# A graph-attention and expert kernel: halves at the front and in the run-out, and the way of the first group's bias

### What is the reference?

```python
# attention layer on normalised x
xn = layernorm(x)
v, q, k = relu(xn @ Wv + bv), relu(xn @ Wq + bq), relu(xn @ Wk + bk)
att = softmax((q @ k.T) * adj - 9e15 * (1 - adj))
x = x + relu(att @ v @ Wo + bo)
# expert layer on normalised x: each graph takes its best 2 of 8 experts
xl = layernorm(x)
r = softmax(mean_over_nodes(xl) @ Wr + br)
r = softmax(r * scale)              # scale by the experts' capacity
w, i = softmax(top2(r)), top2_index(r)
y = sum over the two: w * (gelu(xl @ W1[i] + b1[i]) @ W2[i] + b2[i])
x = x + layernorm(y + xl) * gamma + beta
```

### What was edited?

At the front, group 0 is transposed, copied and projected for q in halves, in two banks; VectorE normalises half of group 1 as it did half of group 0; one filling matmul is taken off the start and one behind the transposed bias rows. In the run-out GpSimd finds the root for group 12 with pow, in place of ScalarE and VectorE; VectorE adds group 13's result instead of GpSimd; the last group's probabilities are transposed, copied and used in halves. In the second stage group 0's bias no longer comes by products of TensorE and an addition of VectorE, but as that of the other groups, through the scratch in DRAM, added by GpSimd after the weighted sums; its statistics move into the step of group 1. At the end the last scaling goes ahead of the last pow.

```diff
-WARM_START = 7
+WARM_START = 6
...
# sync
                 if live(g + 1):
-                    wait(sp, bias2_in[(c + 1) % 2], 16 * (i + c // 2))
+                    wait(sp, bias2_in[(c + 1) % 2], 16 * (i + (c + 1) // 2))
                     after(sp, bias2_in[(c + 1) % 2], i, 16)
                     load_bias2(g + 1, (c + 1) % 2)
...
             load_bias2(1, 1)
+            load_bias2(0, 0)
             run_steps(sp, group_step, 1, 6, GROUPS - 2, GROUPS - 3 + STORE_LAG)
...
# gpsimd
-                    normalise(g, g % 2, 0, xn_ready, G // 2 if g == 0 else 0)
+                    normalise(g, g % 2, 0, xn_ready, G // 2 if g < 2 else 0)
...
                 if s == GROUPS - 1:
                     negative_mask(s)
+                if s == GROUPS - 1:
+                    late_root_of(s % 2, CHAIN1 * (s + 2) + 1)
                 if live(g):
-                    pool.wait_ge(ln_ready, g + 6)
+                    if s == GROUPS - 1:
+                        pool.wait_ge(late_root, 1)
+                    else:
+                        pool.wait_ge(ln_ready, g + 6)
                     pool.wait_ge(xnT_in_psum, g + 1)
                     normalise(g, (g + 1) % 2, 1, xl_ready)
...
+            def late_root_of(par, aggregated):
+                pool.wait_ge(ln_chain, aggregated)
+                pool.wait_ge(half_ready, 1)
+                nc.gpsimd.tensor_scalar(var_eps[:, G:2 * G], mv[:, par, G:2 * G, 1], LN_EPS, 1.0,
+                                        ALU.add, ALU.mult).then_inc(pool_prep, 1)
+                nc.gpsimd.tensor_scalar(neg_mean[:, par, G:2 * G], mv[:, par, G:2 * G, 0], -1.0, 0.0,
+                                        ALU.mult, ALU.add).then_inc(pool_prep, 1)
+                pool.wait_ge(pool_prep, 2)
+                nc.gpsimd.tensor_tensor(rstd[:, par, G:2 * G], var_eps[:, G:2 * G], neg_half[:, :],
+                                        ALU.pow).then_inc(late_root, 1)
...
             def drain():
-                g = GROUPS - DRAIN
-                pool.wait_ge(rel_ready, g + 1)
-                nc.gpsimd.tensor_tensor(group(x_res, g), group(x_res, g), rel[:, :],
-                                        ALU.add).then_inc(x1_ready, 1)
...
                 if live(g) and not (isinstance(g, int) and g == 0):
-                    wait(pool, bias2_in[c % 2], 16 * (i + (c + 1) // 2))
+                    wait(pool, bias2_in[c % 2], 16 * (i + c // 2 + 1))
                     after(pool, bias2_in[c % 2], i, 16)
                     nc.gpsimd.tensor_tensor(group(xl_res, g), group(xl_res, g), group(b2bc, g),
                                             ALU.add).then_inc(res_ready, 1)
+                if g == 1:
+                    pool.wait_ge(bias2_in[0], 16)
+                    pool.wait_ge(z_done, G)
+                    nc.gpsimd.tensor_tensor(group(xl_res, 0), group(xl_res, 0), group(b2bc, 0),
+                                            ALU.add).then_inc(first_res_ready, 1)
...
+            scale_half(GROUPS - 2, 1, 4)
             pool.wait_ge(last_var, 1)
             nc.gpsimd.tensor_tensor(rstd[:, 1, 0:G], var_eps[:, 0:G], neg_half[:, :],
                                     ALU.pow).then_inc(last_root, 1)
-            scale_half(GROUPS - 2, 1, 4)
             add_half(GROUPS - 2, 1, 4)
...
# scalar
+            def half_probT(n):
+                cut = slice(n * GD // 2, (n + 1) * GD // 2)
+                act.wait_ge(probT_in_psum, GROUPS + n)
+                nc.scalar.activation(probT[:, cut], (b_p, b_w)[n][:, cut],
+                                     ACT.Copy).then_inc(half_probT_ready, 1)
...
                 if s == -1:
-                    keep_xnT(0)
+                    act.wait_ge(half_xnT_in_psum, 1)
+                    nc.scalar.activation(xlT_res[:, 0:GD // 2], b_t[:, 0:GD // 2], ACT.Copy
+                                         ).then_inc(half_xnT_ready, 1)
+                    act.wait_ge(xnT_in_psum, 1)
+                    nc.scalar.activation(xlT_res[:, GD // 2:GD], b_v[:, GD // 2:GD], ACT.Copy
+                                         ).then_inc(xnT_ready, 1)
...
                 if s == GROUPS - 1:
-                    guess_rstd()
                     keep_probT(s - 2)
...
                 act.wait_ge(y_in_psum, g + 2)
+                half_probT(0)
                 act.wait_ge(rden_ready, g + 2)
...
                 relu_graphs(rel, b_q, (g + 1) % 2, range(G // 2, G), half_rel_ready)
-                keep_probT(g + 2)
+                half_probT(1)
...
# vector
-                    if not chained(s):
+                    if not chained(s) or s == GROUPS - 1:
                         return
...
-                if chained(s):
+                if chained(s) and s < GROUPS - 1:
                     dve.wait_ge(ln_chain, CHAIN1 * (s + 2) + 1)
                     nc.vector.tensor_scalar(var_eps[:, lo:hi], mv[:, par, lo:hi, 1], LN_EPS, None,
                                             ALU.add).then_inc(ln_chain, 1)
...
-                if s == -2:
-                    dve.wait_ge(ln_ready, 1)
+                if -3 < s < 0:
+                    dve.wait_ge(ln_ready, s + 3)
                     for j in range(G // 2):
-                        op = nc.vector.tensor_scalar(graph(xl_res, j), graph(x_res, j),
-                                                     neg_mean[:, 0, j:j + 1], rstd[:, 0, j:j + 1],
+                        b = (s + 2) * G + j
+                        op = nc.vector.tensor_scalar(graph(xl_res, b), graph(x_res, b),
+                                                     neg_mean[:, par, j:j + 1], rstd[:, par, j:j + 1],
                                                      ALU.add, ALU.mult)
                     op.then_inc(first_xn_ready, 1)
...
                 keep_vw(g, b_v)
+                dve.wait_ge(rel_ready, g - 1)
+                nc.vector.tensor_tensor(group(x_res, g - 2), group(x_res, g - 2), rel[:, :],
+                                        ALU.add).then_inc(x1_ready, 1)
...
-            dve.wait_ge(first_res_in_psum, 1)
-            vec.tensor_tensor(group(xl_res, 0), group(xl_res, 0), b_s[:, :], ALU.add
-                              ).then_inc(first_res_ready, 1)
...
+            def first_group_stats():
+                dve.wait_ge(first_res_ready, 1)
+                for j in range(G):
+                    z_stats(j, j, 1)
+                dve.wait_ge(zstats_done, G + 1)
+                aggregate(0, 0, 1)
...
                 for j in range(G):
+                    if g == 1 and j == 2:
+                        first_group_stats()
                     if picks and 0 < j < G - 1:
                         pick(g + 1, j, at[TOP * (j - 1):])
...
# tensor
-                        keep_busy(b_p, 1)
                         pe.wait_ge(qkv_w_in, 16 * 3)
...
-                    if live(s):
+                    if s == 0 and done is q_in_psum:
+                        for n in range(2):
+                            pe.wait_ge((half_xnT_ready, xnT_ready)[n], 1)
+                            cut = slice(n * GD // 2, (n + 1) * GD // 2)
+                            op = nc.tensor.matmul(dst[:, cut], w[:, :], xlT_res[:, cut], start=True,
+                                                  stop=True)
+                        op.then_inc(done, 1)
+                    elif live(s):
...
+            def half_transposes(n):
+                pe.wait_ge(half_prob_ready, n + 1)
+                for j in range(n * G // 2, (n + 1) * G // 2):
+                    cut = slice(j * P, (j + 1) * P)
+                    op = nc.tensor.transpose((b_p, b_w)[n][:, cut], prob[:, cut], ident[:, :])
+                op.then_inc(probT_in_psum, 1)
...
-                for j in range(G):
-                    op = nc.tensor.matmul(b_s[:, j * D:(j + 1) * D],
-                                          denseT[:, j:j + 1].broadcast_to([E, P]), b2_sb[:, :],
-                                          start=True, stop=True)
-                op.then_inc(first_res_in_psum, 1)
...
-                    if isinstance(g, int) and j == 0:
-                        pe.wait_ge(first_res_ready, 1)
```

More of the change, by code:

```diff
@@ L191, in build @@
         first_xn_ready = sem("first_xn_ready")
+        half_xnT_in_psum, half_xnT_ready = sem("half_xnT_in_psum"), sem("half_xnT_ready")
         xn_ready, xnT_in_psum, xnT_ready = sem("xn_ready"), sem("xnT_in_psum"), sem("xnT_ready")
@@ L209, in build @@
         drain_stats, drain_aggr, drain_prep = sem("drain_stats"), sem("drain_aggr"), sem("drain_prep")
-        pool_prep = sem("pool_prep")
+        pool_prep, late_root = sem("pool_prep"), sem("late_root")
+        half_probT_ready = sem("half_probT_ready")
         last_xc_ready, graph_xl_ready = sem("last_xc_ready"), sem("graph_xl_ready")
@@ L222, in build @@
         h_in_psum, gelu_done, e_in_psum = sem("h_in_psum"), sem("gelu_done"), sem("e_in_psum")
-        res_ready, first_res_in_psum, first_res_ready = (
-            sem("group_res_ready"), sem("first_res_in_psum"), sem("first_res_ready"))
```

(66 more changed lines are left out.)

### What did one profiled run look like?

The page is one execution under the profiler, slowest core; times in us unless marked ns, Lnnn a source line. Parts: engine busy times, 40 slices in busy tenths (PEclk is TensorE's granted clock), DMA queues, the critical chain, the costliest instruction groups (busy, mean ns, idle before and its releaser), DMA issues.

```text
span 257.7 us, 6943 instructions
## 1 busy us (share of the span) xinstructions
PE 245.4 (95%) x1780; PEld 211.6 (82%) x1781; DVE 190.1 (74%) x809; ACT 202.8 (79%) x660; POOL 195.8 (76%) x293
## 2 busy tenths in 40 slices
PE   8999999999999999997899999999999999999990
PEld 6567777767767767786698999999999999999990
DVE  3786889999999999997563775656666565665675
ACT  2568888999989989988664667888888787888880
POOL 4585576788868868865507479989999999997774
PEclk9999999999999999999869999999999999999996
DMA  6999975000000000000011633345445453444342
GB/s 186 273 294 290 288 227 152 4 0 4 0 1 3 0 1 4 1 0 3 1 42 55 198 114 110 106 125 163 148 138 163 146 151 125 154 142 146 121 124 81
DMA packets 39264, 27.59 MB, mean 107 GB/s; under 512 B 2620, under 2 KB 36759, under 8 KB 39239
## 3 DMA queue, kind: packets, MB, share of 16 engines
q1 hardware_dynamic: 38560, 26.86, 35.9%
q10 hardware_dynamic: 582, 0.27, 0.4%
q0 software_dynamic: 96, 0.20, 0.2%
HBM read 14.90 MB, written 4.23 MB: 74 GB/s over the span
## 4 chain that ended last, share of the span: by engine, by line
PE 56%; POOL 27%; issue 10%; ACT 3%; DVE 3%; DVEq 0%; POOLq 0%; ACTq 0%
POOL xl_res L394 14%; PE bank_q L1334 6%; POOL score L408 5%; PE bank_k L1334 5%; PE bank_y L1334 5%; PE bank_v L1345 5%; PE bank_w L1345 5%; PE bank_t L1345 5%; PE bank_s L1345 5%; PE bank_p L1334 5%; PE bank_p L1133 3%; POOL neg_mask L423 3%; PE bank_v L1195 1%; PE bank_t L1144 1%; ACT rel L570 1%
## 5 line engine op out<-in xcount | busy, mean ns | idle before, releaser
L394 POOL TENSOR_SCALAR xl_res<-x_res,neg_mean,rstd 128x128 f32<-128x128 f32 x114 | 53.3, 481 | 22.2 <-DVE rstd L801 21.2
L1144 PEld LDWEIGHTS bank_t<-ident,xl_res 128*128 128x128 f32 x116 | 14.1, 141 | 16.9 <-issue 8.6
L723 ACT ACTIVATE xl_res<-xl_res,neg_mr,rstd (+1 forms) x60 | 26.8, 512 | 0.2 <-POOL neg_mr L488 0.2
L467 POOL TENSOR_TENSOR x_res<-x_res,beta_bc 128x512 f32<-128x512 f32 x16 | 20.2, 1269 | 8.4 <-DVE w_bc L1029 8.4
L561 ACT ACTIVATE prob<-score,neg_max 128x128 f32<-128x128 f32 x64 | 24.9, 403 | 0.7 <-DVE neg_max L814 0.7
L715 ACT ACTIVATE hT<-bank_p,w_pick 128x128 f32<-128x128 f32 x64 | 18.3, 372 | 9.1 <-PE bank_p L1334 9.1
L715 ACT ACTIVATE hT<-bank_k,w_pick 128x128 f32<-128x128 f32 x64 | 18.3, 370 | 8.9 <-PE bank_k L1334 8.9
L408 POOL TENSOR_TENSOR score<-score,neg_mask 128x512 f32<-128x512 f32 x15 | 19.0, 1270 | 5.1 <-DVE score L831 5.1
L715 ACT ACTIVATE hT<-bank_q,w_pick 128x128 f32<-128x128 f32 x64 | 18.3, 374 | 5.8 <-PE bank_q L1334 5.7
L499 POOL TENSOR_TENSOR xl_res<-xl_res,b2bc 128x512 f32<-128x512 f32 x15 | 19.1, 1272 | 3.5 <-DMA b2bc<-bias_scratch 3.5
L1055 DVE SCALAR_TENSOR_TENSOR xl_res<-bank_t,w_bc,xl_res 128x128 f32<-128x128 f32 x32 | 11.0, 342 | 14.3 <-PE bank_t L1345 14.2
(11 more groups left out here) (180 smaller groups left out, 744.1 us busy)
## 6 DMA issues: line engine op xcount, KB each, us to landing
w_pick<-w_sb SPq DMA_DIRECT2D x62, 129.0 KB, 2.0
x_res<-in_x SPq DMA_DIRECT2D x16, 256.0 KB, 5.4
b2bc<-in_adj SPq DMA_DIRECT2D x16, 256.0 KB, 5.5
b2bc<-bias_scratch SPq DMA_DIRECT2D x15, 256.0 KB, 3.4
out<-x_res SPq DMA_DIRECT2D x13, 256.0 KB, 3.4
w_sb<-in_L_ffn_W SPq DMA_DIRECT2D x1, 1024.0 KB, 7.3
out<-x_res SPq DMA_DIRECT2D x4, 128.0 KB, 1.9
out<-x_res ACTq DMA_DIRECT2D x2, 128.0 KB, 1.9
```

The costliest lines, as they stand in the source:

```text
L394: op = nc.gpsimd.tensor_scalar(graph(xl_res, g * G + j), graph(x_res, g * G + j), neg_mean[:, par, n:n + 1], rstd[:, par, n:n + 1], ALU.ad ...
L467: nc.gpsimd.tensor_tensor(by_graph(group(x_res, g)), by_graph(group(x_res, g)), repeat(beta_bc[:, :], G), ALU.add).then_inc(shifted, 1)
L723: last = nc.scalar.activation(graph(xl_res, g * G + j), graph(xl_res, g * G + j), ACT.Identity, scale=rstd[:, at, j:j + 1], bias=neg_mr[:, ...
L1144: op = nc.tensor.transpose(dst[:, j * P:(j + 1) * P], src[:, j * P:(j + 1) * P], ident[:, :])
```

### How fast was the old version?

| what | value |
|---|---|
| time, median of 3 runs | 259.44 us (259.16 to 259.78) |
| the profiled execution: its own time, its span | 259.73 us, 257.7 us |
| TensorE, VectorE, ScalarE, GpSimd busy | 95%, 74%, 79%, 76% of the span |
| first stage with run-out, to the routing's first product | about 0 to 127 us |
| second stage, from the first expert product | about 132 to 252 us |
| picked weights by DMA, 129 KB: issue to landing | 2.0 us |
| bias from the scratch, 256 KB: issue to landing | 3.4 us |

### What did the forecast say?

First-stage engines wait in a ring, VectorE limits the run-out, and TensorE works without gaps in the second stage. Front 0.4, run-out -0.8, switch 1.3, end -0.3 sum to +0.6 us: 260.0 us, range 257.6 to 261.2.

### What happened to the run time?

The kernel now needs 1.4% more time.

The changed kernel takes 262.34 us (median of 4, 260.76 to 263.32); the kernel before, on the same chip, 259.30 us (258.76 to 259.78). The ratio is 1.0138, with a 95% interval of 1.0102 to 1.0174: slower by 1.4%. In the profiled executions the span went from 257.7 to 260.7 us.

What follows compares the result with a forecast made beforehand.

Steps and rivals of the forecast that it cites:

- The late weights: Switch to experts: group 2's first weights, behind group 0's bias landing and group 2's bias load, come at 149.3, not 148.08.
- The step that set the sign: Switch to experts: the queue waits for group 0's bias to land before loading group 2's; about +1.3 us, slower, chance 0.53.
- The clock: Switch to experts: no clock change was forecast behind TensorE's wait for group 2's weights; no size was given.
- The term for the switch: Switch to experts: the gain from removed bias products is gone through later weights, and about +1.3 us remains.
- The removed products: Switch to experts: eight bias products, 1.15 us with overlap, leave TensorE, but late weights take the gain away.
- strongest way to a faster end: Switch to experts: weights land before TensorE asks, removed products count in full, -1.1 instead of +1.3: 257.6 us.
- Run-out: End of first stage: VectorE, the limit, loses a variance step and the wait for GpSimd's addition; about -0.8 us.
- Front: Kernel start: VectorE's half of group 1 delays the variance ScalarE needs for group 0's k; first scores about +0.4 us.
- End: Kernel end: the last scaling moves into an idle stretch ahead of pow, the store starts earlier; about -0.3 us.

### Why was the prediction right in its sign and too small in its size?

The main cause of the measured 1.4% is the wait that the change puts into the DMA queue. Before it loads group 2's bias the queue waits until group 0's has landed, and group 2's first expert weights stand behind that in the same queue. TensorE stands 2.88 us for them and then runs some 6 us at half clock, 3.1 us of loss beside the wait. With group 0's bias made by TensorE as before, and all else changed, the kernel took 258.74 us against 262.34. The prediction had the wait and forecast +0.6 us, 260.0 us, with 257.6 to 261.2 as the range; it had nothing for the clock.

- **The late weights: right in kind, near in time partly by luck.** The prediction followed the landing of group 0's bias load, the next load, the register load and the weights' landing to a start of group 2's products at 149.3 us, less the 0.4 that front and run-out were to give. It was 148.69. Two misses nearly cancel in it. At group 0's third set of products the kernel was 1.90 us ahead (133.03 against 134.93), where 0.4 was forecast; from there to group 2's products it lost 2.35 us, where 1.3 was forecast. A part of the second miss is a wait of 0.7 us of the queue for the store of the bias to the scratch, which landed after 3.31 us, in the kernel before after 1.8; the prediction did not count it, and why the store took longer is open. The step that set the sign is shown twice: that wait for group 0's load alone, put into the kernel before, took it from 259.36 to 261.0 us; with the wait taken out, the changed kernel went from 262.34 to 259.25 us.
- **The clock: the step that failed.** The term for the switch, +1.3 us, priced the wait as a shift of TensorE's start and nothing more. TensorE stood 2.88 us, the granted clock fell from 1.00 to 0.50, and four sets of eight products took 6.66 us instead of 3.57. That is +3.1 us which the sum lacked, some 2.8 by the clock and the rest, 0.26, by the slower first set behind any wait. Filling the wait with six products kept the clock at 1.00 and the kernel took 260.75 us. The kernel before shows what the low clock costs, at the routing (0.50 from 127 to 133 us, a set of eight in 1.5 us), and the prediction did not use it. It does not show the cause: there the clock fell with no idle time of TensorE over 0.70 us in the 8 us before. The Trainium skill's page "TensorE: Matmul & The Clock Gate", section "HAM oscillation — how this bites in real kernels", describes this pattern, a wait for a DMA between bursts of products behind which the clock is back at half; this trace agrees, with 0.50 behind the 2.88 us, though the waits described there are longer, some 3 to 5 us. Waits of 1.96 and 1.4 us at the same place, in the two kernels with the queue's wait put alone into the kernel before and with it taken out of the changed one, left the clock at 1.00. Among the changed kernel's four launches the one with a mean granted clock of 0.984 took 260.76 us, those at 0.971 to 0.973 took 262.02 to 263.32. So the clock's part seems to differ from launch to launch; a trace is there of one launch alone (262.66 us).
- **The removed products: right that their gain is lost.** The prediction's strongest way to a faster end, 257.6 us, was that the weights come in time and the 1.1 us of products count in full. With the weights issued ahead of the wait the kernel took 258.82 us, and a stretch with the same work took 17.10 us against 16.89 before: TensorE, now earlier, stands three times for weights that VectorE copies, and 1.3 us are gone again. VectorE is late there by group 1's bias (it waits 2.11 us), by two copies of 1.90 us together and by group 0's statistics; which of these counts most was not tried.
- **Run-out: right.** About -0.8 us was forecast, by a row maximum 0.6 us earlier and an addition moved from GpSimd to VectorE. It shows best where the front's delay was still there: with group 0's bias made as before, GpSimd's step at 106 us, ahead of the run-out, began 0.59 us later than in the kernel before, and the sums that start the routing came 0.16 us earlier (126.64 against 126.80), a gain of 0.75. In the changed kernel the sums came 0.80 us earlier (126.00), but a part of that was won before the run-out. The first expert product came 1.26 us earlier (131.25 against 132.51), as the clock, low around the routing, was back sooner (between 130 and 131 us, before between 133 and 134). The change does not assure this last: with the weights issued first, and the same run-out, the clock too was back only between 133 and 134 us.
- **Front: right at its place, carried on only in part of the traces.** The forecast was +0.4 us, as VectorE's half of group 1 holds up the variance that ScalarE needs before it keeps group 0's k. It came as 0.62 us at the first scores (12.78 against 12.16), behind a wait of 1.67 us of ScalarE for that variance; 0.20 us of it was there already when group 0's root was found (6.18 against 5.98). It was still 0.63 at 55 us. But in this trace it was not carried on: by 96 us the changed kernel was 0.3 us ahead. GpSimd's steps are not all alike. In some it waits 1.8 us for the layer norm's scale, in most 0.5. Between 70 and 95 us the kernel before had two of the long ones (first fence), the changed kernel one (second); the short ones are left out:

```profile
72.61 2.16 POOL L394 TENSOR_SCALAR xl_res<-x_res,neg_mean,rstd 128x128 f32<-128x128 f32 x4 [1.83 <-DVE rstd L801]
...
93.25 2.16 POOL L394 TENSOR_SCALAR xl_res<-x_res,neg_mean,rstd 128x128 f32<-128x128 f32 x4 [1.84 <-DVE rstd L801]
```

```profile
...
79.84 2.16 POOL L396 TENSOR_SCALAR xl_res<-x_res,neg_mean,rstd 128x128 f32<-128x128 f32 x4 [1.84 <-DVE rstd L830]
...
```

  With group 0's bias made as before, and the same first stage as in the changed kernel, the long steps came as in the kernel before, and the delay was carried on: GpSimd's step at 106 us began at 106.84 us there, at 106.25 in the kernel before and at 105.75 in the changed kernel.
  What sets which steps are long was not tried.
- **End: no gain.** The forecast was -0.3 us by the last scaling ahead of pow. Both spans end 7.9 us behind the start of TensorE's last set (249.82 and 252.82 us). The scaling now runs beside VectorE's last variance step, which takes 0.29 us instead of 0.17 and ends at 255.79 us, just behind the scaling (255.76). Pow needs that variance, so it and the last group's stores behind it come 0.13 us later, and those stores now end the kernel.

In the spans: 0.45 us later at group 2's first products (148.69 against 148.24 in the chains of waits; 0.9 forecast), 3.1 in the four slow sets (none forecast), 0.5 won back behind it, since the kernel before had a few short gaps there, nothing at the end: 3.0 us in all, where +0.6 was forecast.

### What carries over to other kernels?

A wait in a queue that works in order holds up everything behind it: before a load gets a wait, look at what the same queue has to bring next, and who needs that first. A gap of TensorE in a stretch at full clock costs its length and may cost slow products behind it: here 2.88 us did, 1.96 and 1.4 us did not. So a forecast needs a range that holds both; what the slow products cost is in the profile, wherever the clock already dips. Work taken off the busiest engine can gain nothing if other engines feed it in the same stretch and do not get earlier with it.

### What did the runs show of the hardware that was not expected?

TensorE stood 2.88 us in one kernel and its clock fell to half; in two others it waited 1.96 and 1.4 us at the same place, and the clock stayed at 1.00. A transfer of 129 KB between two places of the on-chip memory landed after 3.57 us when three loads of 256 KB had been issued right ahead of it, against a median of 2.0 us. The store of the 32 KB bias to the scratch landed after 3.1 to 3.6 us in the four kernels in which group 0's bias came through the scratch and was used, and after 1.8 us in the other three; the cause was not tried.
